# Output products of a Hawk + RWKV block: one fp32 pass or three fp32r passes

**Trace summary.** One profiled execution on the slowest core, in us unless ns is written; L12 is line 12 of the kernel. 1 busy time (PEld: TensorE's weight loads), 2 busy tenths in 40 slices (PEclk: granted clock), 3 DMA queues, 4 the chain that ended last, 5 costly groups with the idle time before them and its releaser, 6 DMA issues.

```text
span 87.9 us, 930 instructions; the slowest of 8 cores (87.2 to 87.9 us)
## 1 busy us (share of the span) xinstructions
PE 80.8 (92%) x314; PEld 55.1 (63%) x314; DVE 63.2 (72%) x109; ACT 56.5 (64%) x77; POOL 13.0 (15%) x29
## 2 busy tenths in 40 slices
PE   3977997999999979999999999999999999999950
PEld 3966895445878847888846888888854444444400
DVE  0088899999999949796399999994005998953330
ACT  6015996967799286877999979299989990000000
POOL 3000000189888440000000000000000000000000
PEclk9999999999999999999999999999999999999999
DMA  1977002586613069900000000000000000003233
GB/s 11 275 173 260 3 0 60 91 241 219 223 73 119 0 36 322 290 12 0 0 0 0 7 0 0 0 0 0 0 0 0 0 0 0 0 18 126 95 119 119
DMA packets 3140, 6.36 MB, mean 72 GB/s; under 512 B 448, under 2 KB 704, under 8 KB 3136
## 3 DMA queue, kind: packets, MB, share of 16 engines
q1 hardware_dynamic: 3136, 6.31, 25.1%
HBM read 5.26 MB, written 1.05 MB: 72 GB/s over the span
## 4 chain that ended last, share of the span: by engine, by line
PE 59%; POOL 13%; DVE 13%; DMA 4%; issue 4%; ACT 2%; POOLq 1%; DVEq 0%
PE psA L297 23%; PE psB L297 20%; PE psB L480 6%; PE psC L480 6%; POOL sp L884 5%; POOL sp L883 4%; DMA x_in<-x 4%; PE psC L297 4%; DVE stats L669 2%; DVE xk L713 2%; DVE xr L713 2%; PE psC L338 1%; DVE xt_lo L697 1%; DVE xr L706 1%; POOL sp L886 1%
## 5 line engine op out<-in xcount | busy, mean ns | idle before, releaser
L732 DVE SCALAR_TENSOR_TENSOR y<-u,par,y 128x512 f32<-128x512 f32 x18 | 12.7, 747 | 2.5 <-ACT y L545 2.4
L598 ACT ACT_TABLE_LOAD x9 | 11.5, 1283 | 0.9 <-PEq L941 0.7
L297 PE MATMUL psA<-xt_hi,w_hi 128*128 128x256 f32 (+1 forms) x24 | 7.1, 366 | 0.0
L297 PE MATMUL psA<-y_hi,w_hi 128*128 128x512 f32 x18 | 7.1, 394 | 0.0
L297 PE MATMUL psA<-y_hi,w_lo 128*128 128x512 f32 x18 | 7.0, 390 | 0.0
L297 PE MATMUL psB<-ident 128*128 128x128 f32 x28 | 5.6, 379 | 1.5 <-POOL minus_half L895 1.5
L844 DVE TENSOR_TENSOR a<-a,y 128x512 f32<-128x512 f32 x3 | 1.9, 693 | 6.6 <-ACT a L593 6.6
L297 PE MATMUL psA<-xt_hi,w_lo 128*128 128x256 f32 (+1 forms) x24 | 6.6, 342 | 0.0
L297 PEld LDWEIGHTS psB<-ident 128*128 128x128 f32 x28 | 5.3, 290 | 1.5 <-POOL minus_half L895 1.5
L297 PE MATMUL psA<-xt_lo,w_hi 128*128 128x256 f32 (+1 forms) x24 | 5.5, 338 | 0.0
L669 DVE BATCH_NORM_STATS2 stats<-x_in 128x6 f32<-128x256 f32 x8 | 2.9, 414 | 3.4 <-DMA x_in<-x 3.4
(11 more groups left out here) (111 smaller groups left out, 172.6 us busy)
## 6 DMA issues: line engine op xcount, KB each, us to landing
x_in<-x SPq DMA_DIRECT2D x4, 256.0 KB, 3.3
x_in<-x_t SPq DMA_DIRECT2D x2, 512.0 KB, 5.2
z<-weights SPq DMA_DIRECT2D x2, 384.0 KB, 5.9
w_full<-weights SPq DMA_DIRECT2D x3, 256.0 KB, 2.5
out_t<-acc SPq DMA_DIRECT2D x3, 256.0 KB, 2.0
a<-weights SPq DMA_DIRECT2D x1, 576.0 KB, 5.1
hb<-weights SPq DMA_DIRECT2D x1, 576.0 KB, 5.3
w_full<-weights SPq DMA_DIRECT2D x1, 384.0 KB, 4.6
```

What stands on the lines that cost most here:

```text
L297: return nc.tensor.matmul(dst, lhs, rhs, start=start, stop=stop)
L598: nc.scalar.activation(table_probe[:, 1 + n:2 + n], table_probe[:, 0:1], function)
L732: V.scalar_tensor_tensor(out=y[:, c, :], in0=u[:, c, at:at + T], scalar=pcol("conv_w", c * TAPS + n), in1=y[:, c, :], op0=ALU.mult, op1=AL ...
```

**Timings so far.**

| | before |
|---|---|
| time, median of 3 runs | 89.68 us (89.42 to 89.99) |
| time of the profiled execution | 89.64 us |
| its span on the slowest core | 87.9 us |
| spans of the eight cores | 87.2 to 87.9 us |
| granted TensorE clock, all cores | 0.995 to 1.000 |
| TensorE matmuls busy | 80.8 us (92%) |
| VectorE busy | 63.2 us (72%) |
| ScalarE busy | 56.5 us (64%) |
| GpSimd busy | 13.0 us (15%) |
| DMA traffic | 6.36 MB |

**Task.**

```
xn = layernorm(x)                                          # 8 x 1024 x 256
u, gate = xn @ Wi.T, xn @ Wg.T                             # to 384 channels
y = causal_conv4(u) + conv_b
ig, rg = sigmoid(y @ lru_Wi.T + bi), sigmoid(y @ lru_Wg.T + bg)
alpha = exp(-8 * softplus(lam) * rg)
h[t] = alpha[t] * h[t-1] + sqrt(1 - alpha[t]**2 + 1e-6) * ig[t] * y[t]
z = gelu(gate) * h
xr, xk = mixes of xn and the token before (mu_r, mu_k)
ffn = sigmoid(xr @ W_r.T) * (relu(xk @ W_k.T)**2 @ W_v.T)
out = x + z @ Wo.T + ffn                                   # Wo: 256 x 384
```

**Patch.** Wo is added to the weights that are split, with its high half rounded on ScalarE and its low half subtracted on VectorE. z of group A is rounded and subtracted on VectorE; z of group B is rounded on ScalarE and subtracted on VectorE, channel block by channel block. `project_out` takes three fp32r passes in place of one fp32 product.

```diff
-    SPLIT = ("Wi", "Wg", "lru_Wi", "lru_Wg")
+    SPLIT = ("Wi", "Wg", "lru_Wi", "lru_Wg", "Wo")
...
+        zA_hi = sb("zA_hi", [P, KH, T], F32R)
+        zA_lo = sb("zA_lo", [P, KH, T], F32R)
+        z_hi = [zA_hi, y_hi]
+        z_lo = [zA_lo, y_lo]
...  project_out (TensorE)
+                def onto(c, tile, rhs, k, stop=False):
+                    return nc.tensor.matmul(v_psum[g][:, c, :], weight(tile, "Wo", k, c * P, (c + 1) * P),
+                                            rhs[g][:, k, :], start=False, stop=stop, skip_group_check=True)
+
                 pe.wait_ge(rv_ready, g + 1)
                 if g == A:
-                    pe.wait_ge(w_loaded["Wo"], 16)
-                    pe.wait_ge(z_ready, 1)
+                    pe.wait_ge(w_lo_ready["Wo"], 1)
+                    pe.wait_ge(z_hi_ready, 1)
                 for c in range(KD):
                     for k in range(K):
                         if g == B and c == 0:
-                            pe.wait_ge(zB_ready[k], 1)
-                        e = nc.tensor.matmul(v_psum[g][:, c, :], full_weight("Wo", k, c * P, (c + 1) * P),
-                                             z[g][:, k, :], start=False, stop=(k == K - 1), skip_group_check=True)
+                            pe.wait_ge(zB_hi_ready[k], 1)
+                        onto(c, w_hi, z_hi, k)
+                        onto(c, w_lo, z_hi, k)
+                    if g == A and c == 0:
+                        pe.wait_ge(z_lo_ready, 1)
+                    for k in range(K):
+                        if g == B and c == 0:
+                            pe.wait_ge(zB_lo_ready[k], 1)
+                        e = onto(c, w_hi, z_lo, k, stop=(k == K - 1))
                     e.then_inc(ready, 1)
...  ScalarE
             take_xt_B()
+            round_weight("Wo")
             act.wait_ge(decay_ready, 1)
...
             tanh_receptance(B)
+            act.wait_ge(ig_ready[KH - 1], 2)
+            for c in range(KH):
+                act.wait_ge(zB_ready[c], 1)
+                nc.scalar.activation(z_hi[B][:, c, :], z[B][:, c, :], ACT.Copy).then_inc(zB_hi_ready[c], 1)
...  VectorE
             mix_r(B)
+            split_weight("Wo")
...
             V.tensor_tensor(z[A][:, :, :], z[A][:, :, :], hb[A][:, :, :], ALU.mult).then_inc(z_ready, 1)
+            dve.wait_ge(z_ready, 1)
+            V.tensor_copy(z_hi[A][:, :, :], z[A][:, :, :]).then_inc(z_hi_ready, 1)
+            dve.wait_ge(z_hi_ready, 1)
+            V.tensor_tensor(z_lo[A][:, :, :], z[A][:, :, :], z_hi[A][:, :, :].bitcast(F32), ALU.subtract
+                            ).then_inc(z_lo_ready, 1)
...
                 V.tensor_tensor(z[B][:, c, :], z[B][:, c, :], hb[B][:, c, :], ALU.mult).then_inc(zB_ready[c], 1)
+            for c in range(KH):
+                dve.wait_ge(zB_hi_ready[c], 1)
+                V.tensor_tensor(z_lo[B][:, c, :], z[B][:, c, :], z_hi[B][:, c, :].bitcast(F32), ALU.subtract
+                                ).then_inc(zB_lo_ready[c], 1)
             dve.wait_ge(xres_loaded[A], 16)
```

More of the change, by code:

```diff
@@ L242, in hawk_rwkv_block @@
         z_ready = sem("z_ready")
+        z_hi_ready = sem("z_hi_ready")
+        z_lo_ready = sem("z_lo_ready")
+        zB_hi_ready = sems("zB_hi_ready", KH)
+        zB_lo_ready = sems("zB_lo_ready", KH)
         zB_ready = sems("zB_ready", KH)
```

**Effect.** The edit saved 2.4% of the run time.

The kernel with the change takes 87.58 us, the median of 6 runs (87.14 to 88.25), against 89.64 us before, the median of 6 (89.42 to 89.99). The ratio is 0.9764, with a 95% interval of 0.9731 to 0.9797: 2.1 us or 2.4% faster. The profiled execution took 87.81 us, its span on the slowest core 86.0 us; the eight cores span 85.0 to 86.0 us at a granted clock of 0.995 to 1.000, as before, so the clock has no part in the difference. Ratios and the times told with them are of executions in which every core was granted a clock of 0.99 or more; two executions of the experiments, 98.3 us with a fourth pass and 94.6 us with an earlier store, had two cores at 0.887 to 0.888 and are left out.

A forecast was written before the change was run, and what follows sets the result against it. The prediction took TensorE's two output products to bind the kernel's end: 89.68 us before, minus 2.1 for three passes, plus 0.3 for A's stores, gives 87.9 us, range 87.3 to 88.7.

The forecast's parts named there:

- allowance: End of the kernel: 0.3 us added because A's stores start later, near 80.2 us, and five stores lie closer together.
- TensorE to bind the end: End of the kernel: output products back to back, 5.15 us for A and 5.16 for B, no wait between them.
- priced a pass at 0.228 us: Output products: 18 fp32r matmuls of 0.228 us take 4.11 us a group; both go from 10.31 to 8.21 us.
- the added splits into idle time: Added rounding and subtractions lie beside TensorE's path, VectorE's in its idle 1.78 us and 6.58 us.
- The rounding of Wo: One ScalarE copy of 128x768, put at 0.74 us, beside the path that sets the end.
- no stall ahead of group B: B's output product: subtractions end near 79.5 us, TensorE asks for the first low block at about 79.8.
- The rival: End stores: 1 MB queued from 80.2 us takes 8 us, ends at 88.2, about 90.0 us total; no own chance stated.

**Why the prediction was right, and what its allowance missed.**

The main cause of the result, 87.58 us against 89.64 (ratio 0.9764, 0.9731 to 0.9797), is TensorE's time for the two output products at the end of the kernel: 10.31 us with fp32 operands, 8.23 us in three passes whose operands are split into a high half, rounded to fp32r, and a low half, the rest. Nothing else on the path that sets the end has changed in length, but for a shift of 0.2 us between the two profiled cores.

- The prediction took TensorE to bind the end, with the two products back to back. That held: in the chain of waits they follow each other without a gap, before and after. With only group A's product in three passes the kernel took 88.48 us against 89.5 (ratio 0.9892), so A's product passes its 1.0 us on to the end, and the other half of the gain comes with B's.
- It priced a pass at 0.228 us from an fp32r stage of the same shape, so 4.11 us a group and 2.1 us saved. Measured: 4.14 and 4.09 us, 2.08 us saved. With a fourth pass added, the same splits and the same order took 10.95 us at the end, and the kernel went to 1.011 times the time before (1.0075 to 1.0145), slower than with fp32 operands; by the median of the eight cores' spans the loss is 0.6 us. The count shows the cause: 24 fp32 records of 0.43 us lie between 36 and 48 fp32r matmuls of 0.227 us. The Trainium skill, in "FP8 and Floating Point Precision", section "TensorE Precision Notes", states that a true fp32 product takes four passes through the array, high and low halves each with each. These traces are near that: a 128x512 fp32 block costs 0.859 us (10.31 us for 12), or 3.8 fp32r matmuls, though the trace shows it as two records and four written-out passes cost 6% more (10.95 against 10.31 us). By that rule the three passes save the product of the two low halves; written out as a fourth pass, that product cost 2.72 us, more than the 2.08 us of the gain.
- It put the added splits into idle time. That held: with all the splits made, but the products left with fp32 operands, the kernel took 89.44 us against 89.5 (ratio 0.9982, 0.9955 to 1.001). The rounding of Wo was put at 0.74 us, which is only the part of a like copy that the chain of waits shows; the copies of that size took 0.84 and 0.88 us before the change. Wo's copy took 0.85 us, and by the third activation of the recurrence gate behind it ScalarE waited for TensorE again, 0.50 us as before.
- It expected no stall ahead of group B, by a margin of a few tenths. There was none. The first high block is written by 77.24 us and TensorE takes it at 78.56; the first low block is written by 78.33 and taken at 79.92; the last low block is written by 79.53 and taken about 80.4 us. So the margins were 1.3, 1.6 and some 0.8 us. The prediction compared the end of the last subtraction with TensorE's request for the first low block; by that comparison the margin was 0.4 us (79.53 and 79.92), as expected.
- The step that missed is the allowance of 0.3 us for group A's stores, which now wait behind VectorE's subtractions. The traces show no such cost: the span ends 2.4 us after the last addition, against 2.45 before, and on all eight cores the gap is 2.39 to 2.53 us, against 2.40 to 2.47. On the slowest core the median 256 KB store did take longer, 2.4 us against 2.0, but the stores overlap, and only the last one counts. Moving A's first store 1.8 us forward again left that gap at 2.47 us. With all the splits made but fp32 operands kept, A's later stores cost nothing either. The sum without the allowance, 89.68 - 2.1 = 87.6 us, is the measured time; with it the prediction of 87.9 us was 0.3 us too long.
- The rival, that stores queue one behind another and the end moves past 88.2 us of the span, fell for the same reason: five stores, 1 MB, were issued from 80.16 us on and the span ended at 86.0, 5.8 us and not 8. They overlap: by the medians, three stores of 2.4 us and two of 1.9 would take some 11 us one after another.

Left open: whether the earlier first store of A costs a little. That kernel's ratio, 0.983 (0.9792 to 0.9867), lies above the change's. The median of its eight cores does not take longer (85.2 to 85.5 us, with the change 85.3 to 85.5), but in four of its six executions a single core took 86.3 to 86.7 us, and none of the four has a trace. Open too is why two executions with the fourth pass had 2.1 and 2.7 us outside the spans, where the others have 1.7 to 1.9.

**What to carry to other kernels.**

Where TensorE sets the end and the operands are fp32, count matmul records: here a 128x512 block with fp32 operands appears as two records of 0.43 us and is worth 3.8 fp32r matmuls, so three passes with split operands save a fifth of its time and a fourth pass gives more than all of it back (10.31, 8.23 and 10.95 us for 12 blocks). That gain reaches the time only if the splits find idle engines and end before TensorE asks for them; read both from the timeline, block by block. Here five stores, 1 MB in all, came closer together, issued over 3.9 us in place of 7.8, and the gap between the last addition and the end stayed at 2.4 us, so price the last store and not the median one.

**What the runs showed of the hardware.**

- A copy that rounds fp32 to fp32r took 0.96 us on VectorE for 128x1536, while the subtraction of the same shape took 1.76 us: the high half is the cheap part of a split there. On ScalarE the copy of a 128x512 block took 0.63 us, where VectorE took 0.42 us for that shape before the change, when it split y, the result of the convolution.
- At the change from fp32 to fp32r operands the first matmul record is 0.80 us long, where the next ones are 0.40 us, and the second starts 0.64 us after it. The first record starts at 74.02 us, 0.56 us before the last fp32 record ends (74.58), so part of its length overlaps that work. The product as a whole shows little of it: A's 18 matmuls took 4.14 us in the chain and B's, which follow fp32r work, 4.09.
